# Expert weights split ahead of the expert stage, and the tokens' expert weights spread by DMA in place of a matmul

**Profiler page.** The page is one execution under the profiler, slowest core; times in us unless marked ns, Lnnn a source line. Parts: engine busy times, 40 slices in busy tenths (PEclk is TensorE's granted clock), DMA queues, the critical chain, the costliest instruction groups (busy, mean ns, idle before and its releaser), DMA issues. The chain is left out here.

```text
span 1227.2 us, 25604 instructions
## 1 busy us (share of the span) xinstructions
PE 1132.7 (92%) x7816; PEld 577.9 (47%) x7816; DVE 1035.3 (84%) x1996; ACT 920.2 (75%) x1741; POOL 409.2 (33%) x587
## 2 busy tenths in 40 slices
PE   6569999999999999999999865999999989999994
PEld 3223333333333333333333243677777756777773
DVE  3669999999999999999999539678777788777887
ACT  6348888888888888888888855666666667666665
POOL 3512335433333333333323235233333222333330
PEclk9769999999999999999999977999999999999998
DMA  5853443323232333323220010000100000000011
GB/s 162 220 148 81 120 116 89 94 76 95 68 103 79 91 77 90 86 84 87 75 73 26 28 32 1 22 21 27 27 23 25 27 12 26 27 21 27 27 56 35
DMA packets 74199, 79.88 MB, mean 65 GB/s; under 512 B 27636, under 2 KB 59252, under 8 KB 73588
## 3 DMA queue, kind: packets, MB, share of 16 engines
q1 hardware_dynamic: 73244, 77.94, 23.5%
q10 hardware_dynamic: 864, 0.79, 0.2%
HBM read 60.87 MB, written 17.04 MB: 63 GB/s over the span
## 5 line engine op out<-in xcount | busy, mean ns | idle before, releaser
L1120 DVE CUSTOM_DVE_ANT_0 junk<-ring_a,corr_add_sb 128x1024 bf16<-128x1024 f32 x512 | 602.2, 1218 | 42.7 <-PE ring_a L658 27.9
L973 ACT ACTIVATE probs<-banks 128x512 f32<-128x512 f32 x1024 | 536.9, 603 | 95.4 <-PE banks L688 92.2
L1390 POOL TENSOR_TENSOR probs<-probs,corr_mul_sb 128x256 f32<-128x256 f32 x256 | 187.1, 731 | 444.1 <-ACT probs L973 443.5
L688 PE MATMUL banks<-stack 60*128 60x128 bf16 (+3 forms) x1792 | 316.0, 290 | 9.4 <-ACT probs L973 6.0
L704 PE MATMUL banks<-probs,v_stage 128*32 128x512 f32 x2048 | 274.3, 608 | 2.5
L688 PEld LDWEIGHTS banks<-stack 60*128 60x128 bf16 x1792 | 129.4, 94 | 286.8 <-ACT probs L973 258.5
L1036 ACT ACTIVATE hid<-banks 128x512 f32<-128x512 f32 x264 | 157.9, 598 | 130.9 <-PE banks L833 130.9
L1278 DVE TENSOR_TENSOR hid_w<-banks,hid 128x512 f32<-128x512 f32 x256 | 177.3, 693 | 87.5 <-ACT hid L1036 83.3
L645 PE MATMUL ring_a<-stack 58*128 58x512 bf16 x512 | 201.2, 395 | 22.7 <-DVE row_max L1120 15.6
L658 PE MATMUL ring_a<-stack 58*128 58x128 bf16 (+2 forms) x1280 | 203.2, 257 | 0.0
L1283 DVE TENSOR_TENSOR hid_lo<-hid_w,hid_hi 128x512 fp32r<-128x512 f32 x264 | 182.2, 690 | 0.1
(11 more groups left out here) (120 smaller groups left out, 904.6 us busy)
## 6 DMA issues: line engine op xcount, KB each, us to landing
stack<-k_dram SPq DMA_DIRECT2D x94, 96.0 KB
stack<-k_dram SPq DMA_DIRECT2D x31, 288.0 KB
u_dram<-part_raw SPq DMA_DIRECT2D x32, 256.0 KB, 2.4
w_raw<-in_w_pairs SPq DMA_DIRECT2D x64, 128.0 KB, 2.0
stack<-q_dram SPq DMA_DIRECT2D x30, 192.0 KB
stack<-q_dram SPq DMA_DIRECT2D x90, 64.0 KB
corr_add_sb<-in_corr_add SPq DMA_DIRECT2D x64, 64.0 KB, 2.8
stack<-in_k_rows SPq DMA_DIRECT2D x32, 120.0 KB
```

The source lines that it names most:

```text
L688: last = nc.tensor.matmul(banks[:, entry % 3, 128 * lo:128 * lo + width], stack[64 * kh:64 * kh + ROWS_B, n % 3, kc:kc + 128], stack[64 * ...
L973: nc.scalar.activation(probs[:, s % NP_SLOTS, i, :], banks[:, b_entry["st", s, i] % 3, :], ACT.Exp).then_inc(st_free, 1)
L1120: nc.vector.tensor_tensor_reduce(out=junk[:, entry % 2, :], in0=ring_a[:, entry % 2, :], in1=corr_add[:, h, 896 - 128 * qt:896 - 128 * qt ...
L1390: nc.gpsimd.tensor_tensor(blk, blk, mul, ALU.mult).then_inc(diag_done, 1)
```

**Starting point.**

| what | value |
|---|---|
| time, median of 3 (lowest to highest) | 1226.92 us (1225.87 to 1227.5) |
| the profiled execution: time, span | 1229.0 us, 1227.2 us |
| busy: PE, DVE, ACT, POOL | 1132.7 us (92%), 1035.3 (84%), 920.2 (75%), 409.2 (33%) |
| matmul instructions | 7816 |
| DMA: moved, mean rate | 79.88 MB, 65 GB/s |
| attention steps, router, experts (read from the windows) | about 90 to 690, 690 to 780, 780 to 1210 us |

**Reference program.**

```python
# x: 4 x 1024 x 128 (T = 4096 tokens, D = 128); 16 heads of 8; E = 64 experts, F = 64, top 8
x = layernorm(x + attention(x))            # 16 heads, distance bias, softmax
def ffn(xf):                               # xf: T x D
    shared = silu(xf @ Ws_up) @ Ws_down
    aff = xf @ centroids.T
    _, idx = top_k(aff + expert_biases, 8)
    w = sigmoid(take_along_axis(aff, idx, axis=1))
    w = w / (sum(w, axis=-1, keepdims=True) + 1e-08)
    cw = zeros((T, E)).at[arange(T)[:, None], idx].add(w)
    h = silu(einsum('td,edf->etf', xf, W_up))
    y = einsum('etf,efd->etd', h, W_down)
    return shared + einsum('etd,te->td', y, cw)
x = layernorm(x + ffn(x))
```

**Patch.** The weights of each pair, and of the shared expert, are split once, by GpSimd in the attention's steps (one set each 6 steps from step 18), written to DRAM as one 256 KB set, and loaded three sets deep in the expert stage; ScalarE rounds each set there with one copy (`round_parts`), once a half. `cw` is transposed as f32, written to DRAM, and loaded for each pair and half with a broadcast DMA into one of three 1 MB buffers `cb`; `weigh` reads it there. The `w_sel` matmul goes. The up results use four PSUM banks in place of two, the shared expert comes first in each half, and the loops of the stage are unrolled. At the start of the attention one more projection is done ahead, the first maxima are transposed after tile 19, and some DMAs are issued in another order.

```diff
 # start of the attention (SyncE queue, then TensorE)
             load_rows(1)
+            for j in (4, 5):
+                late_part_out(j)
+            sp.wait_ge(st_free, b_entry["max", 0] + 1)
+            max_rows_in(0)
             for x in range(LOADS):
                 load_piece(1, x)
-            sp.wait_ge(st_free, b_entry["max", 0] + 1)
-            max_rows_in(0)
-            for j in (4, 5, 7):
...
+            for h in range(2):
+                next_corr(0, h)
+            late_part_out(7)
...
-            for _ in range(4):
+            for _ in range(5):
                 others.pop(0)()
...
-            pe.wait_ge(act_chain, 2 + 2 * B)
-            pe.wait_ge(v_taken, 2 * B)
-            transpose_max(0)
+                if k == 19:
+                    pe.wait_ge(act_chain, 2 + 2 * B)
+                    pe.wait_ge(v_taken, 2 * B)
+                    transpose_max(0)
 # attention: SyncE at step s loads and stores, GpSimd splits after its product of the step
+                m = split_of_step(s, 0)
+                if m is not None:
+                    if m >= 2:
+                        sp.wait_ge(w_split, 2 * (m - 1))
+                    load_raw(m)
+                m = split_of_step(s, 5)
+                if m is not None:
+                    sp.wait_ge(w_split, 2 * (m + 1))
+                    sp.dma_start(w_dram[m, :, :], w_cut[:, m % 2, :]).then_inc(w_cut_out[m % 2], 16)
...
+            def split_weights(m):
+                pool.wait_ge(raw_ld[m % 2], 32 * (m // 2 + 1))
+                if m >= 2:
+                    pool.wait_ge(w_cut_out[m % 2], 16 * (m // 2))
...
+                nc.gpsimd.tensor_copy(high_up.bitcast(f32r), raw_up).then_inc(w_high, 1)
+                nc.gpsimd.tensor_copy(high_down.bitcast(f32r), raw_down).then_inc(w_high, 1)
+                pool.wait_ge(w_high, 2 * m + 2)
+                nc.gpsimd.tensor_tensor(low_up, raw_up, high_up, ALU.subtract).then_inc(w_split, 1)
+                nc.gpsimd.tensor_tensor(w_cut[:, m % 2, 384:512], raw_down, high_down, ALU.subtract).then_inc(w_split, 1)
 # router
-                nc.gpsimd.tensor_tensor(cw_rest[:, c % 2, :, :], cw[:, c % 2, :, :], cw_half[:, c % 2, :, 0:E],
-                                        ALU.subtract).then_inc(pool_chain, 1)
-                pool.wait_ge(pool_chain, c + 1)
-                nc.gpsimd.tensor_scalar(cw_half[:, c % 2, :, E:2 * E], cw_rest[:, c % 2, :, :], 4096.0, None, ALU.mult
-                                        ).then_inc(cw_split, 1)
...
-                        last = nc.tensor.transpose(ring_a[:, n % 2, 64 * t:64 * t + 64].bitcast(f16),
-                                                   cw_half[:, n % 2, t, :], identh[:, :])
+                        last = nc.tensor.transpose(ring_a[0:E, n % 2, 128 * t:128 * t + 128], cw[:, n % 2, t, :],
+                                                   ident32[:, :])
 # expert stage, SyncE
+            def load_parts(n):
+                if n >= 3:
+                    sp.wait_ge(w_two_full, n - 2)
+                sp.dma_start(w_in[:, n % 3, :], w_dram[(n - 1) % W_SETS, :, :]
+                             ).then_inc(w_ld[n % 3], 16)
+            def load_weights_of_tokens(n):
+                half, p = divmod(n, E // 2)
+                if n >= 3:
+                    sp.wait_ge(hw_done, units_of_pairs(n - 2))
+                sp.dma_start(cb[:, n % 3, :],
+                             cw_dram[2 * p:2 * p + 2, 2048 * half:2048 * half + 2048].rearrange("(o e) t -> o e t", o=1)
+                             .to_broadcast([F, 2, 2048])).then_inc(cb_ld[n % 3], 16)
 # expert stage, TensorE
-                    pe.wait_ge(hw_done, unit - 1)
+                if v >= 4:
+                    pe.wait_ge(h_act, v - 3)
...
-                    last = nc.tensor.matmul(ring_b[:, q % 2, :], w, x[:, tok:tok + 512], start=m == 0, stop=m == 2)
+                    last = nc.tensor.matmul(banks[:, v % 4, :], w, x[:, tok:tok + 512], start=m == 0, stop=m == 2)
                 last.then_inc(h_full, 1)
-                if pair is not None:
-                    nc.tensor.matmul(ring_u[:, q % 2, :], w_sel[:, par, :], cw_t[:, tok:tok + 512],
-                                     start=True, stop=True).then_inc(cb_full, 1)
...
+            for v in range(UNITS + DOWN_LAG):
+                if v < UNITS:
+                    up(v)
...
+                if v >= DOWN_LAG:
+                    down(v - DOWN_LAG)
 # expert stage, ScalarE
+            def round_parts(n):
+                act.wait_ge(w_ld[n % 3], 16 * (n // 3 + 1))
+                if n >= 3:
+                    act.wait_ge(dn_done, 4 * (n - 2))
+                nc.scalar.copy(w_two[:, n % 3, :], w_in[:, n % 3, :]).then_inc(w_two_full, 1)
...
+            for v in range(UNITS + 1):
+                if v < UNITS:
+                    gate(v)
+                if v % 4 == 2 and v // 4 + 2 < 2 * W_SETS:
+                    round_parts(v // 4 + 2)
+                if v:
+                    high(v - 1)
 # expert stage, VectorE
-                    nc.vector.tensor_tensor(hid_w[:, q % 2, :], ring_u[:, q % 2, :], hid[:, q % 2, :], ALU.mult
-                                            ).then_inc(hw_done, 1)
+                    if q == 0:
+                        dve.wait_ge(cb_ld[n % 3], 16 * (n // 3 + 1))
+                    nc.vector.tensor_tensor(hid_w[:, v % 2, :], cb[:, n % 3, 512 * q:512 * q + 512], hid[:, v % 2, :],
+                                            ALU.mult).then_inc(hw_done, 1)
```

More of the change, by code:

```diff
@@ L73, in host_constants @@
     corr = slopes[:, None, None].astype(np.float64) * (BETA - dist)
[L74 to L77, removed]
     return {
@@ L266, in build @@
         cw_done = sem("cw_done")
-        cw_hi_done = sem("cw_hi_done")
-        pool_chain = sem("pool_chain")
-        cw_split = sem("cw_split")
+        cw_out = [sem("cw_out0"), sem("cw_out1")]
+        cb_ld = [sem(f"cb_ld{i}") for i in range(3)]
         cwt_full = sem("cwt_full")
         cwt_sb = sem("cwt_sb")
[L272 to L275, removed]
+        raw_ld = [sem("raw_ld0"), sem("raw_ld1")]
+        w_high = sem("w_high")
         w_split = sem("w_split")
-        ws_split = sem("ws_split")
+        w_cut_out = [sem("w_cut_out0"), sem("w_cut_out1")]
+        w_two_full = sem("w_two_full")
+        w_ld = [sem(f"w_ld{i}") for i in range(3)]
         h_full = sem("h_full")
         h_act = sem("h_act")
-        cb_full = sem("cb_full")
         hw_done = sem("hw_done")
@@ L288, in build, with unit, split_of_step, units_of_pairs @@
         out_done = sem("out_done")
-        waited_pool = sem("waited_pool")
         block = ctx.enter_context(nc.Block())
         U_HALF = (E // 2 + 1) * 4
+        UNITS = 2 * U_HALF
         DOWN_LAG = 3
+        def unit(v):
+            half, r = divmod(v, U_HALF)
+            return half, r // 4 - 1, r % 4, half * (E // 2) + r // 4 - 1
+        W_SETS = E // 2 + 1
+        W_FIRST, W_EVERY = 18, 6
+        def split_of_step(s, after):
+            m, r = divmod(s - W_FIRST - after, W_EVERY)
+            return m if r == 0 and 0 <= m < W_SETS else None
+        def units_of_pairs(n):
+            return 0 if n <= 0 else (n - 1) // (E // 2) * U_HALF + ((n - 1) % (E // 2) + 2) * 4
         TILES = 32 * NG
@@ L447, in load_corr, with load_raw, next_corr, late_part_out @@
                              ).then_inc(corr_ld[h], 16)
+            def load_raw(m):
+                src = a["w_pairs"][m, :, :] if m < E // 2 else a["w_shared"]
+                sp.dma_start(w_raw[:, m % 2, 0:128], src[:, 0:128]).then_inc(raw_ld[m % 2], 16)
+                sp.dma_start(w_raw[:, m % 2, 128:256], src[:, 128:256].rearrange("(e f) n -> f e n", e=2)
+                             ).then_inc(raw_ld[m % 2], 16)
+            def next_corr(n, h):
+                sp.wait_ge(a_free, a_entry["tile", 32 * n + 19 + 4 * h] + 1)
+                load_corr(n + 1, h)
+            def late_part_out(j):
+                sp.wait_ge(low_p, j - 3)
+                sp.wait_ge(parts_out[j % 2], parts_count(j - 2))
+                for c in range(NPART):
+                    part_to_dram(j, c)
             def max_rows_in(j):
@@ L535, in _ @@
                     den_back((s - 14) // 8)
[L537 to L541, removed]
+                h = s % 16 // 2
+                if s % 2 == 0 and h < HG and n + 1 < NG and not (n == 0 and h < 2):
+                    next_corr(n, h)
                 if s == 15:
@@ new lines, in _ @@
+            for i in range(2):
+                sp.wait_ge(w_cut_out[i], 16 * ((W_SETS + 1 - i) // 2))
+            for n in range(3):
+                load_parts(n)
+            for c in range(4):
+                cw_to_dram(c)
+            sp.wait_ge(cw_out[0], 16 * 4)
+            for n in range(3):
+                load_weights_of_tokens(n)
+            for c in range(4, N_CHUNK):
+                cw_to_dram(c)
+            sp.wait_ge(cw_out[1], 16 * 4)
+            for n in range(3, 5):
```

(203 more changed lines are left out.)

54 lines of the change are left out of this document (21 added, 33 removed).

**Forecast.** TensorE was taken as the limit of the steady expert stage. 1227 - 59 (matmul) + 11 (engines close together) - 5 (router) - 2 (start) + 3 (attention) = 1175 us, stated as 1172 us, range 1150 to 1200 us.

**Outcome.** Change in run time: -3.3%.

The changed kernel takes 1186.88 us (median of 4, 1185.41 to 1189.94) against 1227.02 us (median of 4) before: a ratio of 0.9671, 95% interval 0.9652 to 0.969, 40 us less. The profiled execution has a span of 1183.6 us.

The account below looks back on a forecast made before the run.

Parts of the forecast that it names:

- the one matmul less: Steady expert stage, TensorE: one matmul gone from 256 of 264 units, 256 x 0.232 = 59 us gained.
- The deduction for three engines close together: Expert stage: TensorE 1.39, VectorE 1.29, ScalarE 1.26 us a unit; delays of `high` give back 0.04 us a unit, 11 us.
- The step that failed is the router: Router: two GpSimd operations and a ScalarE copy fewer a chunk; 5 us gained of TensorE's 9.0 us wait.
- The start and the attention: Start: 2 us gained, mostly from the 3.2 us wait for the maxima; attention: 3 us lost to added GpSimd operations.
- The strongest way to end slower: Expert-stage DMA: some 225 GB/s needed; at only 162 GB/s a pair takes 7.7 us, the kernel about 1300 us.
- the sum of 1175: Whole kernel: the prediction's terms summed to 1175 us, "perhaps a little less"; the stated forecast was 1172 us.

**Why the prediction was right, and what it missed.**

The prediction gave 1172 us (1150 to 1200) for a kernel that took 1186.88 us: the direction and the cause were right, the gain was 40 us in place of 55.

- **The main cause is the one matmul less.** The prediction said that TensorE limits the steady expert stage, so that a seventh of a unit of 1.62 us goes. It does: with a seventh matmul put back into the changed kernel, and nothing else, it took 1229.15 us, about the time before (1227.96 us beside it); and the kernel before with that matmul alone left out (and so the weighting of the experts) took 1180.9 us. The DMA, the four banks, the weights split ahead and the unrolled loops together changed the kernel of seven matmuls by 1 us; one by one they were not tried, and the DMA is what lets the matmul go.
- **The deduction for three engines close together, 11 us, was near in size, but gave only part of the cause.** The expert stage lost 14.4 us of the 59 that the matmul is worth. The prediction said that a rounding copy on ScalarE would now and then delay the next high part (ScalarE's rounded copy of the product). That happens: one unit in four takes 1.58 us in place of 1.40, and 66 x 0.18 is 12 us. But with the copies moved to idle GpSimd the time stayed at 1187.05 us. What the prediction missed is that VectorE had nothing spare either: it counted VectorE's busy time, 1.29 us a unit, while VectorE's starts lie 0.61 + 0.79 = 1.40 us apart, since the product waits for the buffer that VectorE's instruction just before it (the remainder, product less high part) reads. That wait stood in the kernel before too, hidden by a unit of 1.62 us. Four buffers in place of two, alone, gave 1184.5 us; four buffers and the copies on GpSimd gave 1173.84 us and units of 1.385 us. That the size came out near with half of the cause is in part luck.
- **The step that failed is the router: of the 9.0 us that TensorE waited there the prediction counted 5 as gained.** TensorE's wait for GpSimd did fall, to 5.4 us, and the router's last transposes came 3.3 us earlier after the end of the attention; yet the stretch from the end of the attention to the first expert matmul grew from 55.5 to 59.3 us. SyncE issued three 1 MB loads ahead of the store of the fifth chunk of tokens' weights; ScalarE waited 9.1 us for that store, and TensorE 7.3 us. With two of the loads issued behind the stores the kernel took 1180.9 us, 6 us less, and TensorE's wait was 2.6 us. The prediction looked at which operations leave the chain and not at what stands in the queue in front of the new DMA.
- **The start and the attention, 1 us slower in all by the prediction, came out 2.9 us faster:** the first product with v came 3.8 us earlier, and the attention itself grew by 0.9 us. The prediction charged 3 us for 96 us of new GpSimd work in the attention; the work was 47 us. In all traces the first product comes at 71.0 to 72.8 us with the new start and at 75.0 and 76.6 us with the old one, so the start did become shorter; the attention took 638.6 to 642.1 us with the change and 637.7 and 639.1 us without it, so its growth is small and not clear of the scatter. The order of the DMAs at the start was not tried alone.
- **The strongest way to end slower, DMA below the need of some 225 GB/s, did not happen.** Outside its beginning, its end and the seam of its halves, the slices of the expert stage move 218 to 233 GB/s, and no engine waited for a load of the tokens' weights. The sum of the need was a little low: 1024 KB and 256 KB are 1.31 million bytes, not 1.25, so four units of 1.39 us need 236 GB/s (with units of 1.385 us 237 was moved); and at 162 GB/s a pair would have taken 8.1 us, not 7.7, which puts that case near 1330 us.
- **The 3 us from the sum of 1175 to the stated 1172 ("perhaps a little less")** had no row behind it and pointed the wrong way.

The two chains account for all that the expert stage lost. With one matmul in seven gone, 59 us were to be had; the changed kernel's stage became 44.6 us shorter, and with four buffers and the copies on GpSimd it became 59.0 us shorter (440.5 to 381.5 us).

GpSimd's copy slows VectorE's product of two SBUF tensors from 0.69 to 0.91 us, and the remainder to 1.10 us. The Trainium skill, "SBUF — State Buffer", section "SBUF: two separate sides", states that a VectorE instruction with two SBUF inputs and a GpSimd instruction that reads SBUF take one port pair in turn. These rows agree that such a pair collides; that one fully waits for the other they do not show. Before the change the product read one input from PSUM, and it stayed at 0.69 us in each of the 164 times that it overlapped a GpSimd instruction, while the remainder, with both inputs in SBUF, reached 0.88 us (minimum, median and maximum ns):

```profile
L1283 DVE TENSOR_TENSOR hid_lo<-hid_w,hid_hi x264: 673/681/880, 774.5 to 1208.7; 128x512 fp32r<-128x512 f32 x132
L1278 DVE TENSOR_TENSOR hid_w<-banks,hid x256: 675/693/694, 772.1 to 1201.8; 128x512 f32<-128x512 f32 x128
```

The Trainium skill, "VectorE: DVE Perf Modes", section "The DRAIN you can't avoid", says of a chain of copies that a semaphore after each costs nothing extra. For the two instructions here, which are not copies, the measurement is otherwise: VectorE starts 0.61 us apart without a wait on its own last result, and 0.79 us apart with one.

**What to carry to other kernels.**

When one of three engines of similar load is relieved, read the next limit from the distance between an engine's starts, not from its busy time: VectorE's wait for a result that it has itself just produced is not listed as idle in these views, and costs 0.18 us here. If moving a delay to another engine changes nothing, look for a second chain of the same length before dropping the theory; the two edits gave 0 and 2 us alone and 13 us together. And before large loads are issued early on a queue, check which small store behind them somebody is waiting for.

**What the runs showed of the hardware that was not expected.**

In the changed kernel a broadcast load of 1 MB (two rows of 8 KB, each to 64 partitions) landed in 5.0 us at the median, 4.7 to 8.8, the longest being the third of three issued together, while the core moved some 226 GB/s; the same few rows read 64 times were no slower than the need. With the rounding copies on GpSimd and two buffers, a 128x512 cast on GpSimd ran between 0.61 and 1.07 us beside VectorE; the smallest is as fast as ScalarE's 0.62 us for the same copy, so what counts against GpSimd here is the collision and not its pace.
